# Context attention in turns of two chunks with TensorE's program written out, and early loads for the masked attention, in a two-layer decoder kernel

### Which function is being tuned?

```python
x = _layernorm(x + _L0_attn_ref(x, ...))                      # causal self-attention, 16 heads
x = _layernorm(x + _L0_xattn_ref(x, ctx, ctx, ...))           # attention to the context, 16 heads of 8
x = _layernorm(x + _L0_ffn_ref(x, ...))                       # top-2 experts
x = _layernorm(x + _L1_attn_ref(x, ...))                      # self-attention with a bias table
x = _layernorm(x + _L1_xattn_ref(x, ctx, ctx, mask, ...))     # one masked head of 128, to the context
x = _layernorm(x + _L1_ffn_ref(x, ...))                       # experts that choose their tokens

def _L0_xattn_ref(q, k, v, W_q, W_k, W_v, W_o, b_o):
    qh = jnp.einsum('bsd,hdk->bhsk', q, W_q)
    kh = jnp.einsum('bsd,hdk->bhsk', k, W_k)
    vh = jnp.einsum('bsd,hdk->bhsk', v, W_v)
    scores = jnp.einsum('bhqk,bhsk->bhqs', qh, kh) * inv_sqrt_dk
    attn = jax.nn.softmax(scores, axis=-1)
    ctx = jnp.einsum('bhqs,bhsk->bhqk', attn, vh)
    return ctx.transpose(0, 2, 1, 3).reshape(b, s, h * d_k) @ W_o.T + b_o

def _L1_xattn_ref(query, key, value, mask, Wq, bq, Wk, bk, Wv, bv):
    ...
    scores = jnp.einsum('nqd,nkd->nqk', Q, Kp) / jnp.sqrt(jnp.float32(DQ))
    scores = jnp.where(mask, jnp.float32(-1000000000.0), scores)
    w = jax.nn.softmax(scores, axis=2)
    return jnp.einsum('nqk,nkd->nqd', w, V)
```

### Which lines change?

Three things are altered. In the context attention the work of two chunks becomes one turn: scores, two max units, scores, two max units, then all other units of both chunks, then the weighted values of the two chunks before; before, the other units stood between the max units of one chunk and the scores of the next. One V unit moves from chunk 9 to 10, and ScalarE does both exponentials of a turn before it moves the turn's units. TensorE's program for the context attention is written out for all steps; the other engines keep their loops. The loads of the first four pairs of the masked attention (columns and rows, not masks) are issued in the block of the second self-attention, into tiles that are held from there on.

```diff
-def self_attention(core, layer):
+def self_attention(core, layer, held=None):
...
+            if held is not None:
+                for t in range(held.SLOTS):
+                    held.load_columns(sp, t, t)
+                    held.load_rows(sp, t, t)
...
-def units_by_chunk(plan, h):
-    chunks = []
-    for c in range(CHUNKS):
-        others = [(kind, k) for kind, k in plan.get(c, []) if h == 0 or kind not in ("den", "y")]
-        before = [unit for unit in others if unit[0] in ("den", "shift")]
-        chunks.append(before + [("max", 2 * c), ("max", 2 * c + 1)] + [unit for unit in others if unit not in before])
-    return chunks
+def units_by_turn(plan, h):
+    turns = []
+    for m in range(CHUNKS // 2):
+        others = [(kind, k) for c in (2 * m, 2 * m + 1) for kind, k in plan.get(c, [])
+                  if h == 0 or kind not in ("den", "y")]
+        turns.append([("max", k) for k in range(4 * m, 4 * m + 4)] + others)
+    return turns
...
     PLAN = {0: [("K", 0)], 2: [("K", 1)], 3: [("shift", 0)], 4: [("K", 2)], 5: [("den", 0)],
-            6: [("V", 0)], 7: [("shift", 1)], 8: [("V", 1)], 9: [("V", 2)], 11: [("y", 0)]}
+            6: [("V", 0)], 7: [("shift", 1)], 8: [("V", 1)], 10: [("V", 2)], 11: [("y", 0)]}
...
             def step(s, u, i):
-                for c in range(CHUNKS):
-                    if has(s, 0, B):
-                        scores(s, u, i, c)
-                    for kind, k in Units.CHUNK_UNITS[u % 2][c]:
+                for m, turn in enumerate(Units.TURNS[u % 2]):
+                    for n, (kind, k) in enumerate(turn):
+                        if n in (0, 2) and has(s, 0, B):
+                            scores(s, u, i, 2 * m + n // 2)
                         if units.has(kind, s):
                             make[kind](s, u, i, k)
-                    if c % TAIL == TAIL - 1:
-                        for back in range(TAIL, 0, -1):
-                            at = c + 1 - TAIL - back
-                            if at >= 0 and has(s, 0, B):
-                                weighted_values(s, u, i, at)
-                            if at < 0 and has(s, 1, B + 1):
-                                weighted_values(s - 1, (u - 1) % SLOTS, i, at + CHUNKS)
-                if isinstance(s, int) and s == -3:
+                    for at in (2 * m - 2, 2 * m - 1):
+                        if at >= 0 and has(s, 0, B):
+                            weighted_values(s, u, i, at)
+                        if at < 0 and has(s, 1, B + 1):
+                            weighted_values(s - 1, (u - 1) % SLOTS, i, at + CHUNKS)
+                if s == -3:
                     queries()
-            in_steps(pe, *steps, step)
+            for s in range(-3, B + 1):
+                step(s, s % SLOTS, s // 2)
...
+class Held:
+    SLOTS = 4
+    EVEN = 112
+    def __init__(self, core, ctx):
+        ...
+        self.ctxT = sb("c1_ctxT", [128, self.SLOTS, 2, SK])
+        self.rows = sb("c1_rows", [CHUNK, self.SLOTS, 2, CHUNKS, D])
+        ...
+    def load_columns(self, eng, t, u):
+        for b in range(2):
+            eng.dma_start(self.ctxT[:, u, b, :], self.dram["ctxT"][2 * t + b]).then_inc(self.ctx_loaded[u], 16)
+    def load_rows(self, eng, t, u):
+        for b in range(2):
+            keys = self.dram["ctx"][2 * t + b].rearrange("(p c) d -> p c d", c=CHUNKS)
+            for part in (slice(0, self.EVEN), slice(self.EVEN, CHUNK)):
+                eng.dma_start(self.rows[part, u, b, :, :], keys[part]).then_inc(self.rows_loaded[u], 16)
...
-                wait_pos(sp, s_ready, t - 3)
-                for b in range(2):
-                    sp.dma_start(ctxT[:, u, b, :], dram["ctxT"][2 * t + b]).then_inc(ctx_loaded[u], 16)
+                if has(t, SLOTS, PAIRS):
+                    wait_pos(sp, s_ready, t - 3)
+                    held.load_columns(sp, t, u)
...
-                wait_pos(sp, o_ready, t - 3)
-                for b in range(2):
-                    ...
+                if has(t, SLOTS, PAIRS):
+                    wait_pos(sp, o_ready, t - 3)
+                    held.load_rows(sp, t, u)
...
-        self_attention(core, 1)
-        layer_norm(core, "n3")
-        masked_attention(core)
+        with ExitStack() as held_ctx:
+            held = Held(core, held_ctx)
+            self_attention(core, 1, held)
+            layer_norm(core, "n3")
+            masked_attention(core, held)
```

More of the change, by code:

```diff
@@ L523 @@
     PLAN = {0: [("K", 0)], 2: [("K", 1)], 3: [("shift", 0)], 4: [("K", 2)], 5: [("den", 0)],
-            6: [("V", 0)], 7: [("shift", 1)], 8: [("V", 1)], 9: [("V", 2)], 11: [("y", 0)]}
-    CHUNK_UNITS = [units_by_chunk(PLAN, 0), units_by_chunk(PLAN, 1)]
-    ORDER = [[unit for chunk in chunks for unit in chunk] for chunks in CHUNK_UNITS]
+            6: [("V", 0)], 7: [("shift", 1)], 8: [("V", 1)], 10: [("V", 2)], 11: [("y", 0)]}
+    TURNS = [units_by_turn(PLAN, 0), units_by_turn(PLAN, 1)]
+    ORDER = [[unit for turn in turns for unit in turn] for turns in TURNS]
     PAIR = ORDER[0] + ORDER[1]
@@ L586, in context_attention @@
     P_SLOTS = 4
-    TAIL = 2
     core.measured = PAIRS - 1
@@ L851, in move_sums @@
                     nc.vector.tensor_copy(sums[:, :, 1 - h, :], psO[:, :, 0:S]).then_inc(o_moved, 1)
-                for c in range(CHUNKS):
-                    if c == 2 * TAIL - 1 and isinstance(s, int) and s >= B - 2:
+                for m, turn in enumerate(Units.TURNS[h]):
+                    if m == 1 and isinstance(s, int) and s >= B - 2:
                         move_sums()
-                    for kind, k in Units.CHUNK_UNITS[h][c]:
+                    for kind, k in turn:
                         if not units.has(kind, s):
                             continue
-                        if (kind, k) == ("max", 2 * TAIL + 1) and has(s, 1, B - 2):
+                        if (kind, k) == ("max", 5) and has(s, 1, B - 2):
                             move_sums()
@@ L876, in step @@
                                 nc.vector.bn_stats(core.stats[:, i - 2, :], x[:, i - 2, :])
-                    if h == 0 and units.has("den", s) and 5 <= c < 5 + HG:
-                        j = c - 5
-                        if j == 0:
+                    if h == 0 and units.has("den", s) and m in (3, 4):
+                        if m == 3:
                             units.wait_read(dve, s, i, ("den", 0))
                             wait_pos(dve, heads_made, i - 1)
-                        nc.vector.reciprocal(rden[:, j, :, :], den[:, j, :, :]).then_inc(rden_made, 1)
-                        if j == HG - 1:
+                        for j in (2 * m - 6, 2 * m - 5):
+                            nc.vector.reciprocal(rden[:, j, :, :], den[:, j, :, :]).then_inc(rden_made, 1)
+                        if m == 4:
                             dve.wait_ge(rden_made, HG * i)
@@ L944, in step @@
             def step(s, u, i):
-                for c in range(CHUNKS):
-                    if has(s, 0, B):
+                for m, turn in enumerate(Units.TURNS[u % 2]):
+                    for c in (2 * m, 2 * m + 1):
+                        if not has(s, 0, B):
+                            continue
                         n = CHUNKS * s + c
@@ L1232, in _, with masked_attention @@
             in_blocks(dve, NBLK, block_of_tokens)
-def masked_attention(core):
+class Held:
+    SLOTS = 4
+    EVEN = 112
+    def __init__(self, core, ctx):
+        sb, ps, sem = tools(core.nc, ctx)
+        self.dram = core.dram
+        self.ctxT = sb("c1_ctxT", [128, self.SLOTS, 2, SK])
+        self.rows = sb("c1_rows", [CHUNK, self.SLOTS, 2, CHUNKS, D])
+        self.ctx_loaded, self.rows_loaded = ([sem(f"c1_{n}_loaded{v}") for v in range(self.SLOTS)] for n in ("ctx", "rows"))
+    def load_columns(self, eng, t, u):
[6 more added lines that the diff above has]
+                eng.dma_start(self.rows[part, u, b, :, :], keys[part]).then_inc(self.rows_loaded[u], 16)
+def masked_attention(core, held):
     nc, dram, x, xT = core.nc, core.dram, core.x, core.xT
     scale = float(D) ** -0.5
-    SLOTS = 4
-    EVEN = 112
+    SLOTS = held.SLOTS
     core.measured = PAIRS - 1
@@ L1249, in masked_attention @@
         qk_pair = sb("c1_qk_pair", [128, 2, 2, QP])
-        ctxT = sb("c1_ctxT", [128, SLOTS, 2, SK])
-        rows = sb("c1_rows", [CHUNK, SLOTS, 2, CHUNKS, D])
+        ctxT, rows = held.ctxT, held.rows
         mask_words = sb("c1_mask", [128, SLOTS, SK // 4], I32)
@@ L1268, in masked_attention @@
             "filled", "q_ready", "q_made", "qk_ready", "qk_made", "b_ready", "b_made"))
-        ctx_loaded, rows_loaded, mask_loaded = ([sem(f"c1_{n}_loaded{v}") for v in range(SLOTS)]
-                                                for n in ("ctx", "rows", "mask"))
+        ctx_loaded, rows_loaded = held.ctx_loaded, held.rows_loaded
+        mask_loaded = [sem(f"c1_mask_loaded{v}") for v in range(SLOTS)]
```

(8 more changed lines are left out.)

### What did one profiled run look like?

The page is one execution under the profiler, slowest core; times in us unless marked ns, Lnnn a source line. Parts: engine busy times, 40 slices in busy tenths (PEclk is TensorE's granted clock), DMA queues, the critical chain, the costliest instruction groups (busy, mean ns, idle before and its releaser), DMA issues. The chain is left out here.

```text
span 1800.7 us, 45718 instructions
## 1 busy us (share of the span) xinstructions
PE 1538.4 (85%) x17226; PEld 1037.8 (58%) x17226; DVE 984.7 (55%) x2226; ACT 866.4 (48%) x1409; POOL 361.9 (20%) x314
## 2 busy tenths in 40 slices
PE   5995699999989999999988599889966677769997
PEld 2662166666656566665666477646633444648886
DVE  3554467776767676776773566555443333371223
ACT  1444056665666565665666422333334444463441
POOL 4442222222222222222210200054200000010000
PEclk9996589999999999999999599899978888789999
DMA  3003133333323233332320100000079998200000
GB/s 98 1 0 128 44 95 95 96 96 94 95 72 88 82 95 95 86 82 79 90 57 2 71 1 1 6 1 0 0 212 232 245 251 212 119 1 1 1 0 21
DMA packets 65969, 137.08 MB, mean 76 GB/s; under 512 B 30080, under 2 KB 39664, under 8 KB 64912
## 3 DMA queue, kind: packets, MB, share of 16 engines
q1 hardware_dynamic: 65808, 134.68, 27.7%
HBM read 89.45 MB, written 0.92 MB: 50 GB/s over the span
## 5 line engine op out<-in xcount | busy, mean ns | idle before, releaser
L868 DVE TENSOR_REDUCE c_thirds<-c_ring 112x1 f32<-112x500 f32 x768 | 480.8, 669 | 222.0 <-PE c_ring L746 221.8
L950 ACT ACTIVATE c_P<-c_psE 125x896 f32<-125x896 f32 x384 | 348.7, 921 | 176.5 <-PE c_psE L789 175.8
L746 PE MATMUL c_ring<-c_Kst,c_Qst 64*112 64x500 f16 x768 | 200.5, 417 | 43.2 <-DVE c_thirds L868 14.4
L703 POOL TENSOR_TENSOR c_k_hi<-c_keys_f,c_one 128x500 f16<-128x500 f32 x96 | 97.9, 1020 | 547.0 <-ACT c_keys_f L925 249.0
L789 PEld LDWEIGHTS c_psE<-c_Qst,c_Kst 64*125 64x125 f16 x3072 | 124.5, 137 | 115.1 <-ACT c_P L950 54.7
L789 PE MATMUL c_psE<-c_Qst,c_Kst 64*125 64x112 f16 x3072 | 170.7, 232 | 19.1 <-issue 18.1
L801 PE MATMUL c_psO<-c_P,c_V 125*32 125x168 f32 x3072 | 172.7, 318 | 0.0
L746 PEld LDWEIGHTS c_ring<-c_Kst,c_Qst 64*112 64x112 f16 x768 | 72.8, 133 | 98.2 <-DVE c_thirds L868 51.4
L737 PE MATMUL c_ring<-c_ctxT,c_wk 128*128 128x500 f32 x192 | 121.8, 722 | 6.8 <-DMA c_ctxT<-in_ctxT 6.0
L313 POOL TENSOR_TENSOR s_Kbd<-s_K,head_of_row 128x896 f32<-128x896 f32 x64 | 106.6, 1688 | 104.0 <-PE s_psS L367 95.2
L1605 ACT ACTIVATE m_hidden<-m_psH,m_b 128x448 f32<-128x448 f32 x128 | 74.9, 633 | 101.2 <-PE m_psH L1535 101.0
(11 more groups left out here) (273 smaller groups left out, 2363.9 us busy)
## 6 DMA issues: line engine op xcount, KB each, us to landing
c_ctxT<-in_ctxT SPq DMA_DIRECT2D x64, 750.0 KB, 5.0
c_Kst<-c_k_hi SPq DMA_DIRECT2D x256, 93.8 KB
c_rows<-in_ctx SPq DMA_DIRECT2D x32, 672.0 KB
c_Kst<-c_k_lo SPq DMA_DIRECT2D x128, 93.8 KB
c_Qst<-c_q_hi SPq DMA_DIRECT2D x256, 14.0 KB
c_mask<-in_mask SPq DMA_DIRECT2D x32, 82.0 KB
c_rows<-in_ctx SPq DMA_DIRECT2D x32, 78.0 KB
c_Qst<-c_q_lo SPq DMA_DIRECT2D x128, 14.0 KB
```

Source lines behind the costliest of these rows:

```text
L703: nc.gpsimd.tensor_tensor(k_hi[:, 1 - h, part], keys_f32[:, part], one[:].to_broadcast([128, THIRD]), ALU.mult).then_inc(k_hi_made, 1)
L746: nc.tensor.matmul(ring[units.bank(h, unit)][0:PT, 0:THIRD], Qst[v][strips[half], g, 2 * half:2 * half + 2, :], Kst[v][strips[half], g, TH ...
L868: nc.vector.tensor_reduce(thirds[:, tile, third:third + 1], bank[0:PT, 0:THIRD], AX.X, ALU.max).then_inc(read["max"], 1)
L950: nc.scalar.activation(P[:, c % P_SLOTS, :, :].rearrange("p g (a n) -> p a g n", a=2), psE[0:CHUNK, c % 2, :, 0:2 * GC].rearrange("p a (g ...
```

### What were the times without the change?

| | us |
|---|---|
| time before, median of 3 runs (1785.4 to 1792.52) | 1786.72 |
| profiled execution: its own time / its span | 1802.85 / 1800.7 |
| TensorE matmul busy, VectorE busy, ScalarE busy, over the span | 1538.4, 984.7, 866.4 |
| TensorE (scores of the masked attention) waiting for the context's columns | 59.5 in 14 waits |
| TensorE (scores of the context attention) idle with nothing but "issue" ahead | 18.1 in 5 waits |
| TensorE (max units) waiting for VectorE to read a bank | 14.4 in 40 waits |
| TensorE (max units) waiting for the stacked keys' DMA | 12.4 in 11 waits |

### Did it help?

Run time went up by 2.0%.

| | before | after |
|---|---|---|
| median of 4 runs, us | 1787.65 | 1823.97 |
| ratio (95% interval) | | 1.0196 (1.0151 to 1.0241) |
| profiled execution: its own time / its span | 1802.85 / 1800.7 | 1816.46 / 1814.6 |
| one step of the context attention (first to last of its 28 loads of columns on SyncE, over 27) | 24.03 | 25.68 |
| first score of the masked attention to the end of the span | 470.6 | 432.9 |

The change makes the kernel 36 us slower, by 27 to 43 us.

The account below looks back on a forecast made before the run. The prediction took TensorE to bound the context attention and transfers the masked attention. Its terms, +98 (turns) - 38 (early loads) - 15 (written-out loop) - 10 (key waits) = +35 us, gave 1822 us, range 1765 to 1880 us.

Parts of the forecast that it names:

- The turns: Context attention: TensorE loses 0.65 us, between 0.51 and 0.85 us, in five turns of 30 full steps: +98 us.
- The early loads: Masked attention: four pairs move 12 MB, 48 us, out of the stage; refills wait for free slots, so -38 us.
- The program written out: Context attention: TensorE's five loop edges cost some 30 us; VectorE and ScalarE keep their loops, so -15 us.
- the stacked keys: Context attention: TensorE's waits for the stacked keys, 12.4 us, shrink as steps lengthen: -10 us.
- the halving of the 30 us: Context attention: of some 30 us for TensorE's edges only 15 us are gained, as VectorE's and ScalarE's edges remain.
- The strongest way to the other side: Whole kernel: a turn loses only 0.3 us (+45 us), edges return 30, key waits 12, loads 48 us: 1742 us.

### Why was the prediction right, and which of its terms were off?

The prediction was 1822 us, and 1824 was measured, slower as forecast. The main cause of the outcome is that TensorE now waits for VectorE to free one of three PSUM banks in every turn of the context attention. The waits rose from 17 to 111 us in the traces, and the kernel before with its units in turns, and the other two parts left out, was 93 us slower (1792.6 to 1885.8 us). The two other parts gave back 30 us (early loads alone) and 36.5 us (TensorE's program written out alone). Two runs took the waits away: with VectorE's reductions cut to half their columns they fell to 7 us and the time to 1760 us; with one unit moved back between the max pairs, on TensorE and on ScalarE, they fell to 18 us and the time to 1752 us.

**The turns, counted as +98 us: right, 93 us measured.** The prediction read the price from one place of the old trace: at the end of each step four max units already stood in a row, and the unit behind them started 2.01 us after the scores, with 0.34 and 0.17 us of recorded waiting on the way. In the trace after the change every turn shows these two waits; in over half of the turns the unit behind starts 2.00 or 2.01 us after the scores, in the others up to 2.51 us. Counted were 0.65 us in each of five turns a step, chosen between the recorded 0.51 us and 0.85 us for the full delay; with the turns alone a step took 3.1 us more, 0.62 us for each of the five. That the choice between the two fell so near was luck, as no row decided it. The recorded 0.51 us would have been too little because the waits are not the same in all turns: before many key units the second is 0.26 or 0.47 us in place of 0.17, and in the last turn of every other step the first is 0.83 us in place of 0.34. The recorded waits rose by 94 us in all, which is 0.63 us for each of the 150 turns that were counted.

How the wait arises can be followed in the rows. A reduction of 500 columns takes VectorE 0.67 us by itself and four in a row take 2.43 us, while TensorE needs twice 0.58 us for the scores and max units of a turn. With three banks TensorE can be three units ahead. A key or value unit of 1.1 us between the pairs was the time in which VectorE caught up, and the old order had one in five of six turns. The Trainium skill, "Perfetto Trace Analysis", section Optimizing Tensor Performance, advises that independent matmul groups rotate through different PSUM banks so that one's evacuation overlaps the next group's matmuls. The trace agrees as far as it goes: the banks rotate before and after, and what decided over 94 us of waiting was which units follow one another in the rotation of three.

**The early loads, counted as -38 us: right in kind, too large.** Alone they gave 30 us (ratio 0.9820 to 0.9905, or 17 to 32 us). In the traces the stretch from the masked attention's first score to the end took 465.3 to 470.6 us in three runs with late loads and 432.9 to 446.5 us in five with early ones, 27 us less on average. The prediction took 48 us of transfers out of the stage and gave some of it back, as refills wait for slots to come free. That wait is in the trace: in the stage's first 20 us the DMA share fell from 1.03 to 0.31. By these two shares some 14 us of transfer time are lost there (an estimate), which leaves 34 us of the 48. Afterwards the transfers run at 250 GB/s as before and bound the rest of the stage, so TensorE's waits for the columns fell from 59.5 only to 30.9 us.

**The program written out, counted as -15 us, and -10 us for the stacked keys: too small together, 36.5 us measured.** The step that failed is the halving of the 30 us that were counted for the five edges of the loop, the jumps back between its passes of four steps. The prediction held that VectorE and ScalarE, which keep their loops, would show edges of their own once TensorE's were gone. No such wait is in the trace: at the edge VectorE stands idle for 1.24 us and ScalarE for 0.71 us, and what ends both is TensorE. With the program alone written out, TensorE is busy 97.7% of a stretch of 100 us at the full clock (1.00, 2.4 GHz), where before the granted clock over such stretches was 0.95 to 0.97; the stretches at 1.2 GHz behind the edges went with the idle time. The wait for the keys shrank about as far as counted, from 12.4 to 4.2 us, but not for the reason given, that steps lengthen. With the program alone written out steps were 1.5 us shorter than before and the wait was 5.4 us; with the unit back between the max pairs on TensorE alone steps were as long as after the change (25.74 us against 25.68) and it was 12.2 us. What sets it stays open.

**The sum was right partly by luck.** Measured apart, the terms are +93, -30 and -36.5 us, or +27 (by the ratios in place of the medians +30); the prediction had +98, -38 and -25, or +35. The terms were too slow by 5 us, too fast by 8 and too slow by 11.5. That leaves +8.5 us, which happens to lie on the side on which the whole change, 36 us, stands above the sum of its parts; the intervals of the measurements, 14 to 19 us wide each, allow for that. The strongest way to the other side, at 1742 us, was a turn that loses only 0.3 us because TensorE's own work spreads over the wait. TensorE's program is one fixed order, and the rows show it idle in each of the waits.

**What the edit without a gain taught.** Moving one unit of each turn back between the max pairs on TensorE alone left the time at 1833 us, although TensorE's waits for VectorE fell to 20 us. The second unit of a turn then needed the bank of the first, which ScalarE read only behind two exponentials of 0.92 us, and 81 us of waits for ScalarE replaced those for VectorE. So ScalarE's part of the turns, both exponentials first, makes TensorE wait for a bank of the ring only once (0.7 us, as before) in the order that the change made; in the other order it does so in two or three of the six turns of a step (75 waits in 32 steps). With the unit back on ScalarE too the kernel took 1752 us. Its distance to 1726 us, the estimate from the two gains alone (1792.6 - 36.5 - 30), lies mostly in the context attention: a step takes 23.25 us against 22.56 with the program alone written out, 21 us over 30 steps. Longer waits for the stacked keys are part of that (18.6 us against 5.4); why they are longer stays open.

### What carries over to other kernels?

Before units are regrouped, look for a place in the old trace where the new order already occurs, and read the price there: the same two waits came back in every turn, in over half of them at the same length. The price from one place can be too low where the units behind differ: 0.51 us of waiting were recorded there, and 0.63 us a turn came. In a ring of few banks put a long unit that a slow reader does not touch between short ones that it does, and go through each unit's bank with the order of every engine that reads, since the unit three places behind inherits the bank and its reader's queue. Time the parts of a bundled change apart: here two gains of 30 and 36.5 us were hidden behind a loss of 93. And read a gain from several executions: one trace on each side made it 36.5 us where the medians gave 30.

### What did the runs show of the hardware that was not expected?

Idle time in many short pieces did not lower TensorE's clock: after the change TensorE is idle for 14% of a stretch of 102 us, in waits of mostly 0.17 to 0.5 us, and the granted clock is 1.00 (2.4 GHz). Before, with 6% idle, part of it in a gap of 3.5 us at the loop's edge, the clock over four steps was 0.95; behind that gap it was 0.50 (1.2 GHz) for 4 us, and the key unit there took 2.04 us in place of 1.10. And the edge of a loop is not equally dear on each engine in a given place: TensorE's left it idle for 3.5 us, while VectorE's fitted into 1.24 us and ScalarE's into 0.71 us in which they had nothing to do but wait for TensorE.
